# Routing of the first expert layer moved ahead of most shared tiles, a layer norm in two parts, and the split of the base weights moved into the first layer's expert stage

**Profiler page.** The page is one execution under the profiler, slowest core; times in us unless marked ns, Lnnn a source line. Parts: engine busy times, 40 slices in busy tenths (PEclk is TensorE's granted clock), DMA queues, the critical chain, the costliest instruction groups (busy, mean ns, idle before and its releaser), DMA issues.

```text
span 551.6 us, 8880 instructions
## 1 busy us (share of the span) xinstructions
PE 445.1 (81%) x2623; PEld 346.7 (63%) x2624; DVE 311.2 (56%) x707; ACT 252.7 (46%) x556; POOL 198.2 (36%) x194
## 2 busy tenths in 40 slices
PE   3589889888479992168885999759999999999980
PEld 2447657654235551156663878649888889889970
DVE  5876795864212221645665278245777666766650
ACT  2538766535213333022551266545665555566640
POOL 4100000235500003541000100175888888888741
PEclk9969997999879997588998699968999999999995
DMA  6990000069212212399601234544555555565514
GB/s 208 368 382 27 20 19 2 26 243 256 77 57 82 81 59 86 80 215 211 143 0 58 95 135 190 200 172 153 169 164 163 159 150 152 164 173 162 162 20 95
DMA packets 35866, 74.17 MB, mean 134 GB/s; under 512 B 4280, under 2 KB 27840, under 8 KB 35776
## 3 DMA queue, kind: packets, MB, share of 16 engines
q0 software_dynamic: 11568, 44.31, 29.2%
q1 hardware_dynamic: 24272, 29.53, 15.8%
HBM read 56.13 MB, written 18.74 MB: 136 GB/s over the span
## 4 chain that ended last, share of the span: by engine, by line
PE 65%; DVE 14%; issue 8%; ACT 8%; POOL 2%; DMA 1%; POOLq 0%; DVEq 0%; ACTq 0%
PE bank L1212 17%; PE bank L1665 13%; PE bank L1205 10%; PE bank L1459 6%; ACT att L878 4%; PE bank L1656 4%; PE bank L1657 3%; PE bank L1378 2%; PE bank L1611 2%; PE bank L1613 2%; PE bank L1612 2%; PE bank L1280 2%; DVE wB_parts L2106 2%; DVE att L1871 1%; DVE smax L1870 1%
## 5 line engine op out<-in xcount | busy, mean ns | idle before, releaser
L706 POOL TENSOR_TENSOR rstd<-var_eps,minus_half 128x8 f32<-128x8 f32 (+2 forms) x6 | 7.4, 1240 | 162.9 <-DVE var_eps L1810 162.9
L1205 PE MATMUL bank<-ident,rings 128*128 128x128 f32 x150 | 29.1, 303 | 35.3 <-issue 27.5
L796 POOL TENSOR_TENSOR early<-early 128x512 f32<-128x512 f32 (+1 forms) x46 | 52.1, 1156 | 7.6 <-ACT early L1121 7.2
L1665 PE MATMUL bank<-base_down_hi,hidT_hi 128*128 128x320 f32 x161 | 53.5, 332 | 1.2 <-DVE hidT_lo L2271 1.2
L2235 DVE TENSOR_TENSOR early<-bank,proj 128x512 f32<-128x512 f32 (+1 forms) x92 | 52.9, 615 | 2.6 <-PE bank L1657 1.9
L1665 PE MATMUL bank<-base_down_hi,hidT_lo 128*128 128x320 f32 x161 | 49.7, 309 | 0.0
L1665 PE MATMUL bank<-base_down_lo,hidT_hi 128*128 128x320 f32 x161 | 49.7, 309 | 0.0
L1205 PEld LDWEIGHTS bank<-ident,early 128*128 128x128 f32 x241 | 29.0, 146 | 30.3 <-issue 20.1
L1205 PE MATMUL bank<-ident,early 128*128 128x128 f32 x241 | 37.6, 286 | 10.7 <-POOL tile_expert L666 9.1
L788 POOL DMA_INDIRECT sum_rows<-yrow,add_ids x23 | 37.0, 1610 | 24.6 <-DVE yrow L2259 21.2
L1205 PEld LDWEIGHTS bank<-ident,rings 128*128 128x128 f32 x150 | 19.3, 155 | 40.4 <-issue 33.9
(11 more groups left out here) (285 smaller groups left out, 1092.1 us busy)
## 6 DMA issues: line engine op xcount, KB each, us to landing
base_rows<-proj SPq DMA_DIRECT2D x8, 896.0 KB, 3.5
region<-in_L_ffn_gate_B POOLq DMA_DIRECT2D x2, 1792.0 KB, 16.5
region<-in_L_ffn_up_B POOLq DMA_DIRECT2D x2, 1792.0 KB, 33.7
expert_inputs<-yrow SPq DMA_DIRECT2D x2, 1024.0 KB, 9.0
region<-in_L_ffn_gate_w SPq DMA_DIRECT2D x2, 1024.0 KB, 9.0
region<-in_L_ffn_up_w SPq DMA_DIRECT2D x2, 1024.0 KB, 9.9
region<-in_L_ffn_down_w SPq DMA_DIRECT2D x2, 1024.0 KB, 10.9
rings<-expert_inputs SPq DMA_DIRECT2D x16, 128.0 KB, 2.0
```

The source lines that it names most:

```text
L796: pool.tensor_tensor(hid[:, t % 2, lo:hi], act_g[:, t % 2, lo:hi], hid[:, t % 2, lo:hi], ALU.mult).then_inc(hid1_ready, 1)
L1205: ins = pe.transpose(out[0:blk.shape[1], at:at + rows], blk, idt[0:rows, 0:rows])
L1665: ins = pe.matmul(psum[6][:, at:at + R + D], h[:, f, :], w[:, f, at:at + R + D], start=(f == 0 and w is down_hi and h is hidT_hi), stop=(f ...
```

**Timings so far.**

- median of 3 runs: 552.6 us (551.8 to 554.15)
- profiled execution, its own time: 553.84 us
- its span: 551.6 us
- mean granted TensorE clock, share of full speed: 0.913
- PE, DVE, ACT, POOL busy share: 81%, 56%, 46%, 36%
- chain that ended last, by engine: PE 65%, DVE 14%, issue 8%, ACT 8%, POOL 2%, DMA 1%

**Reference program.**

```python
def L0_ffn(hidden, router_w, gate_w, up_w, down_w, shared_gate_w, shared_up_w, shared_down_w):
    x = hidden.reshape(-1, 256)                  # 1024 tokens
    logits = x @ router_w                        # 8 experts
    expert_idx = argmax(logits)
    score = sigmoid(max(logits))
    xs = x * score[:, None]
    for e in range(8):                           # one expert per token
        m = (expert_idx == e)[:, None]
        xe = where(m, xs, 0.0)
        out += where(m, (silu(xe @ gate_w[e]) * (xe @ up_w[e])) @ down_w[e], 0.0)
    shared = silu(x @ shared_gate_w) * (x @ shared_up_w) @ shared_down_w
    return out + shared

def L1_xattn(x, ctx, wq, wk, wv, wo):            # one head of width 256, keys from ctx and x
    ...
def L1_ffn(x, ...):                              # 8 experts, two per token, F = 896
    base_g, base_u = x @ base_gate, x @ base_up  # in fp32 by parts: hi + lo
    ...
x = x + tanh(g_xattn[0]) * L0_xattn(layernorm(x), ctx, ...)
x = x + tanh(g_ffn[0])   * L0_ffn(layernorm(x), ...)
x = x + tanh(g_xattn[1]) * L1_xattn(layernorm(x), ctx, ...)
x = x + tanh(g_ffn[1])   * L1_ffn(layernorm(x), ...)
```

**Modification.** In the shared stage the last pair's input is turned inside step 1, the logits of the last pair follow the down product of tile 1, and the positions follow step 2 (before: step 4). VectorE chooses, sums and writes the slots ahead of its work on tiles 3 to 7, and ScalarE's exponential and its scaling of the rows move up by one step and more. The split of the base weights moves: ScalarE writes `base_hi` ahead of the first row tile of `ffn0` (before: behind the last), GpSimd writes `base_lo` between the scatters and the gathers (before: behind the layer norm and the factor loads). Since those parts then live beside the expert stage's own tiles, `act_g0` and `hid0` get places of their own. The layer norm behind the gathers is done in two parts, tiles 0 to 3 and 4 to 7: the first part's variances are taken after pair 1, and tiles 0 and 1 are normalised and handed to TensorE ahead of the last pair's addition; the loads of the factors `gate_B` and `up_B` on GpSimd's queue come behind the second part's power.

```diff
--- before.py
+++ after.py
@@ -250,6 +250,11 @@
         p1 = proj.carve([P, 2, P])
         p1T = proj.carve([P, 2, P])
         oT = proj.carve([P, KD, 2 * P])
+        proj.at = after_l1T + 4 * D
+        act_g0 = proj.carve([P, 2, F0])
+        hid0 = [proj.carve([P, F0])]
+        proj.at += D
+        hid0.append(proj.carve([P, F0]))
         proj.next_tenants()
         gu_rows = proj.carve([P, 2, 2, F1])
         after_rows = proj.at
@@ -444,9 +449,9 @@
             [("pT00", 0), ("pT01", 1), ("l1T0", 4), ("l1T1", 5), ("pT10", 2), ("pT11", 3), ("l1T2", 6), ("l1T3", 7),
              ("o0", 0), ("o1", 1), ("xnT0", 4), ("xnT1", 0), ("confT", 6), ("logits012", 7), ("gu_0", 1), ("ointT", 3),
              ("xnT2", 4), ("y", 6)]
-            + [("gu_1", 5), ("hT_0", 2), ("y_0", 3)] + [("gu_2", 1), ("hT_1", 6), ("y_1", 7)] + [("xnT3", 0)]
-            + [("gu_3", 5), ("hT_2", 2), ("logits3", 7), ("y_2", 3)] + [("gu_4", 1), ("hT_3", 6), ("y_3", 7)]
-            + [("gu_5", 5), ("hT_4", 2), ("y_4", 3), ("pos", 6)] + [("gu_6", 1), ("hT_5", 6), ("y_5", 7)]
+            + [("gu_1", 5), ("hT_0", 2), ("y_0", 3)] + [("gu_2", 1), ("hT_1", 6), ("xnT3", 0), ("y_1", 7)]
+            + [("logits3", 4)] + [("gu_3", 5), ("hT_2", 2), ("y_2", 3)] + [("pos", 0)] + [("gu_4", 1), ("hT_3", 6), ("y_3", 7)]
+            + [("gu_5", 5), ("hT_4", 2), ("y_4", 3)] + [("gu_6", 1), ("hT_5", 6), ("y_5", 7)]
             + [("gu_7", 5), ("hT_6", 2), ("y_6", 3)] + [("hT_7", 6), ("y_7", 7)])
         FIRST = NT - 2
@@ -745,12 +750,17 @@
             for n in range(NT):
                 scatter(slot0, n)
+            for k in range(KD):
+                pool.wait_ge(base_hi_ready, k + 1)
+                pool.tensor_tensor(base_lo[:, k, :, :], base_gu[:, k, :, :], base_hi[:, k, :, :].bitcast(F32), ALU.subtract
+                                   ).then_inc(base_lo_ready, 1)
             for s in range(2):
                 pool.wait_ge(row_stored[s], 16 + 16 * (TILES0 // 2))
             for n in range(NT):
                 gather(GA, slot0, n)
-            rstd_of(4)
+            rstd_of(4, 0, NT // 2)
+            rstd_of(5, NT // 2)
             for a, name in enumerate(("gate", "up")):
@@ -758,13 +768,8 @@
                     pool.dma_start(wB1[bass.ts(half, R), bass.ts(a, E * F1)].rearrange("r (e f) -> r e f", e=E),
                                    l1f[f"{name}_B"].rearrange("e r f -> r e f")).then_inc(loaded[f"factors1_{name}"], 16)
-            pool.wait_ge(xn1_ready, 2)
-            for k in range(KD):
-                pool.wait_ge(base_hi_ready, k + 1)
-                pool.tensor_tensor(base_lo[:, k, :, :], base_gu[:, k, :, :], base_hi[:, k, :, :].bitcast(F32), ALU.subtract
-                                   ).then_inc(base_lo_ready, 1)
-            rstd_of(5, 0, FIRST)
-            rstd_of(6, FIRST)
+            rstd_of(6, 0, FIRST)
+            rstd_of(7, FIRST)
             pool.wait_ge(xn_ready, 2 * NT)
             for h in range(2):
@@ -935,7 +940,7 @@
             def shared_silu(t):
                 tail0.wait_full(act, f"gu_{t}")
-                act.activation(act_g[:, t % 2, 0:F0], psum[tail0.bank(f"gu_{t}")][:, 0:F0], ACT.Silu).then_inc(act_g_ready, 1)
+                act.activation(act_g0[:, t % 2, :], psum[tail0.bank(f"gu_{t}")][:, 0:F0], ACT.Silu).then_inc(act_g_ready, 1)
             def shared_hidden_T(t):
                 tail0.wait_full(act, f"hT_{t}")
@@ -966,22 +971,22 @@
             shared_silu(0)
             shared_silu(1)
             shared_hidden_T(0)
-            shared_silu(2)
             shared_hidden_T(1)
             input_T0(3)
+            shared_silu(2)
             shared_silu(3)
             shared_hidden_T(2)
+            act.wait_ge(max_ready, 1)
+            act.activation(score[:, :], best[:, 0, :], ACT.Exp, scale=-1.0).then_inc(score_exp_ready, 1)
             shared_silu(4)
             shared_hidden_T(3)
-            act.wait_ge(max_ready, 1)
-            act.activation(score[:, :], best[:, 0, :], ACT.Exp, scale=-1.0).then_inc(score_exp_ready, 1)
+            act.wait_ge(score_ready, 1)
+            scale_rows(range(0, 4))
             shared_silu(5)
             shared_hidden_T(4)
-            act.wait_ge(score_ready, 1)
-            scale_rows(range(0, 4))
+            scale_rows(range(4, NT))
             shared_silu(6)
             shared_hidden_T(5)
-            scale_rows(range(4, NT))
             shared_silu(7)
             shared_hidden_T(6)
             shared_hidden_T(7)
...
@@ -1046,11 +1055,6 @@
                     copy_front1(stage, i, pieces)
                 stage.wait_full(act, "oT", i)
                 stage.empty(copy(oT[:, :, :], psum[0][:, :].rearrange("p (k t) -> p k t", k=KD)), "oT")
-
-            act.wait_ge(loaded["base1"], 16 * 3)
-            ffn0_tail.wait_emptied(act, "gu1")
-            for k in range(KD):
-                copy(base_hi[:, k, :, :], base_gu[:, k, :, :]).then_inc(base_hi_ready, 1)
             copy_front1(attn1_head, 0, [])
             for pair in range(QUADS):
...
@@ -1399,7 +1403,8 @@
             def logits0(p):
                 tail0.wait_emptied(pe, f"xnT{p}")
-                return logits_of(psum[7][:, bass.ds((p % 3) * 2 * E, 2 * E)], router, inputT0, p)
+                bank = tail0.bank("logits012" if p < 3 else "logits3")
+                return logits_of(psum[bank][:, bass.ds((p % 3) * 2 * E, 2 * E)], router, inputT0, p)
             probs_T(tail0, 0, QUADS - 1, 0)
             pe.wait_ge(loaded["l1_weights"], 16 * 4)
@@ -1422,15 +1427,19 @@
             projection(tail0, 0, QUADS - 1)
             tail0.filled(logits0(2), "logits012")
             shared_step(0)
-            shared_step(1)
-            turn_input(tail0, 0, 3)
-            shared_gate_up(3, lambda: shared_hidden_T(2))
+
+            def turns():
+                shared_hidden_T(1)
+                turn_input(tail0, 0, 3)
+
+            shared_gate_up(2, turns)
+            shared_down(1)
             tail0.claim(pe, "logits3")
             tail0.filled(logits0(3), "logits3")
-            shared_down(2)
+            shared_step(2)
+            positions(tail0, 0, NT, 1)
             shared_step(3)
             shared_step(4)
-            positions(tail0, 6, NT, 1)
             shared_step(5)
             shared_step(6)
             shared_hidden_T(7)
...
@@ -1930,7 +1939,7 @@
             def shared_hidden(t):
                 dve.wait_ge(act_g_ready, t + 1)
-                tail0.empty(tt(hid[:, t % 2, 0:F0], act_g[:, t % 2, 0:F0], psum[tail0.bank(f"gu_{t}")][:, F0:2 * F0], ALU.mult),
+                tail0.empty(tt(hid0[t % 2], act_g0[:, t % 2, :], psum[tail0.bank(f"gu_{t}")][:, F0:2 * F0], ALU.mult),
                             f"gu_{t}")
             def shared_result(t):
@@ -1963,9 +1972,8 @@
             shared_result(0)
             shared_hidden(2)
             shared_result(1)
-            shared_hidden(3)
             tail0.wait_full(dve, "logits3")
-            tail0.empty(ts(logits[:, 6 * E:NT * E], psum[7][:, 0:2 * E], 1.0, None, ALU.mult), "logits3")
+            tail0.empty(ts(logits[:, 6 * E:NT * E], psum[4][:, 0:2 * E], 1.0, None, ALU.mult), "logits3")
             for name in ("logits012", "logits3"):
                 tail0.wait_emptied(dve, name)
@@ -2034,17 +2042,18 @@
             choose(lg, 0, chosen[:, NT:2 * NT, :])
             running_sums(NT, 1)
+            shared_hidden(3)
             shared_result(2)
+            slots(tail0, 0, NT, slot0[:, :], 0)
             shared_hidden(4)
             dve.wait_ge(score_exp_ready, 1)
             step.then(ts(score[:, :], score[:, :], 1.0, None, ALU.add))
             dve.reciprocal(score[:, :], score[:, :]).then_inc(score_ready, 1)
             shared_result(3)
             shared_hidden(5)
-            slots(tail0, 6, NT, slot0[:, :], 0)
+            tile_experts(tile_expert[:, 0:TILES0], ET0, EW0)
             shared_result(4)
             shared_hidden(6)
-            tile_experts(tile_expert[:, 0:TILES0], ET0, EW0)
             shared_result(5)
             shared_hidden(7)
             shared_result(6)
...
@@ -2069,6 +2078,9 @@
             hidden_T0(ffn0_tail, "hT1", 0, 6, 1)
+            def tokens1(pair):
+                ts(xn[:, :, :].rearrange("p a d -> p (a d)"), XN[:, bass.ts(pair, 2 * D)], 1.0, None, ALU.mult).then_inc(xn1_ready, 1)
+
             ga = GA.rearrange("p t d -> p (t d)")
             for t in range(NT):
                 tail0.wait_emptied(dve, f"y_{t}")
@@ -2077,15 +2089,21 @@
                 dve.wait_ge(gathered[p], 2 * 16)
                 step.then(stt(X[:, pair], ga[:, pair], gates[:, 1, 0:1], X[:, pair], ALU.mult, ALU.add))
                 row_stats((2 * p, 2 * p + 1))
-
-            def tokens1(pair):
-                ts(xn[:, :, :].rearrange("p a d -> p (a d)"), XN[:, bass.ts(pair, 2 * D)], 1.0, None, ALU.mult).then_inc(xn1_ready, 1)
-
-            def first_tokens():
-                step.settle()
-                tokens1(0)
-
```

(31 more changed lines are left out.)

**Effect.** The kernel now needs 2.4% less time.

| | before | changed |
|---|---|---|
| median of 4 runs | 552.2 us (550.63 to 554.15) | 539.04 us (538.18 to 539.66) |
| ratio, 95% interval | | 0.9759 (0.9724 to 0.9794) |
| profiled execution, its own time | 553.84 us | 538.18 us |
| its span | 551.6 us | 536.0 us |
| mean granted TensorE clock | 0.913 | 0.922 |

The account below looks back on a forecast made before the run. The prediction took TensorE to set the end, idle in two gaps where the change acts. Gains of 5, 4.6 and 3.1 us less 0.5 us made 12.2 us, so 540.4 us, range 535.5 to 546.5.

Parts of the forecast that it names:

- the first gap: TensorE's 6.40 us idle between shared tiles and first expert tile: earlier slots and scatters all but close it, 5 us gained.
- The second gap: TensorE's 20.55 us idle between expert stage and attention: pair 0 normalised before the last pair's addition, 4.6 us gained.
- the blocked operation: VectorE's 3.59 us nmax in the attention, seemingly blocked by GpSimd's base_lo: moving base_lo away brings about 3.1 us back.
- ScalarE's `base_hi` copy: Ahead of the first row copy on ScalarE: its 3.28 us come first; 2 to 3 us of idle time expected to stay.
- time at the lower clock: Behind the first gap: less time at the half clock, counted within the 5 us gained there.
- The subtraction in the expert stage: GpSimd's 7.89 us base_lo now beside VectorE's two short operations per expert tile: a loss of 0.5 us allowed.
- the attention was to bear later factor loads: Factor loads start some 5 us later relative to the attention; its second and third pair should bear it, no loss summed.
- that rival: No gain, about 553 us: base_lo blocks VectorE 7.89 us and later factor loads stall attention 5 us; no separate chance given.

**Why the prediction was right, and which of its steps were not.**

**The main cause of the gain.** The change made the kernel 13.2 us faster (552.2 to 539.04 us, ratio 0.9759), in two halves. The first is the routing ahead of most shared tiles, which closes the idle time ahead of the first expert tile: with the routing alone changed the kernel took 544.33 us where the one before took 550.85 (ratio 0.9869), and with the routing alone put back the idle time was 6.48 us again and 7.4 us of the gain were gone. The second is the stretch from the last expert product to the scores of pair 3, which fell from 81.20 to 74.16 us through the layer norm in two parts together with the moved split, and took 80.18 us with both undone.

The predicted 540.4 us came within 1.4 us, and that is in part luck. By the traces the gains were 6.3 us larger than the sum had them (1.3 in the first gap, 0.7 in the second, 3.2 around the blocked operation, 0.4 in the expert stage, and 0.7 in pair 0's own products, for which there was no term), and a loss of 5.2 us ahead of pair 3 had been put at nothing.

**The first gap, forecast 5 us, measured 6.3.** That slots and scatters come early enough to fill the gap was right: it went from 6.40 to 1.11 us. Two reasons around it were wrong. First, the 3.3 us of ScalarE's `base_hi` copy were expected to keep TensorE idle for 2 to 3 us. The scatters and the first row load still ended so late that the turned rows were ready at 146.87 us and ScalarE was free at 147.24; with the copy put back behind the expert stage only 0.3 us came back. Second, time at the lower clock was expected to shrink. It didn't: the first four expert products took 3.69 us (3.58 before); the granted clock from 148 to 154 us, where they lie now, was 0.72, and from 154 to 160, where they lay before, 0.65. Not in the forecast was that the positions now have a PSUM bank of their own: the stretch from them to the next transpose took 1.5 us before, 0.6 of it idle while VectorE read the shared bank, and takes 1.0 now.

**The second gap, forecast 4.6 us, measured 5.3.** The step, that TensorE can start on pair 0 before the layer norm of the rest is done, was right: pair 0 is normalised while the last pair's rows are still to be added, and the gap is 15.22 us instead of 20.55.

**The blocked operation, forecast 3.1 us, measured 3.4 and another 2.8 behind it.** The forecast was that a tiny VectorE operation was held by GpSimd's subtraction and would be free once that was moved; this was right. The 128x2 scaling of `nmax` took 3.59 us because GpSimd's subtraction ran; with the subtraction moved away it took 0.17 us, and with it put back 3.58. By the Trainium skill, page "SBUF — State Buffer", section "SBUF: two separate sides", VectorE and GpSimd share a port pair as an exclusive lock, held for a whole instruction, which a VectorE operation needs in a two-port mode, or with two SBUF inputs while GpSimd reads SBUF; the trace agrees, in that the operation ended (246.55 us) with the first of the two subtractions (246.51). No trace shows in which mode the operation ran. The sum missed what the wait did to TensorE: 3.85 us of idle time stood ahead of pair 1's 16 products of queries and keys, which then took 6.55 us; without the wait they took 3.72, a difference of 2.8 us. The granted clock while they ran was 0.56 before (247.9 to 254.5 us) and 1.00 now (232.3 to 236.0).

**The subtraction in the expert stage, allowed 0.5 us.** It cost next to nothing: first to last expert product took 55.28 us before and 55.39 with it. But it was hardly put to the test. It ran from 145.84 to 153.74 us, while the stage was filling, and VectorE had one operation in that time, a product with one operand in PSUM, which took its usual 0.42 us.

**The step that failed: the attention was to bear later factor loads.** The forecast that these loads would start some 5 us later relative to the attention was near (4.5 us), but the attention didn't bear it. TensorE was 18.5 us ahead of the kernel before when it came to pair 3, while the factor loads started only 7 us earlier (223.45 against 230.43 us). The 256 KB of context rows for pair 3, on SyncE's queue, share the DMA engines with them; they were issued at 238.79 and landed at 263.6, after 24.8 us. In all seven kernels traced these rows landed 40.1 to 41.2 us after the first factor load was issued, whether they were issued 15 or 26 us after it. They landed behind the factor loads, whose last bytes moved at about 262 us in the changed kernel. TensorE waited 4.03 us, its next 16 products then took 4.77 us instead of 3.72, and 5.2 us of the lead were lost. With the factor loads issued 4.5 us earlier on GpSimd's queue (15.0 instead of 19.4 us behind the start of the last expert product), between the two powers of the layer norm, the wait was gone and the kernel was 4.2 us faster still (534.36 us, ratio 0.9683). The prediction had a stall of 5 us by the later factor loads among its rivals, with the right size, but left it out of the sum; the other half of that rival, VectorE held through the whole subtraction in the expert stage, didn't come.

**Why the parts don't add up one by one.** With the layer norm alone put back the kernel kept its time (ratio 0.9762), with the split alone put back it lost little (0.9808), but with both put back the stretch to pair 3's scores grew by 6.0 us. With one of the two in place, TensorE already reaches pair 3 0.7 to 1.8 us after its rows have landed, and the second has nearly nothing left to win there. Undoing them one at a time would have called each almost worthless.

What stays open: the profiled executions differ by 2.4 us more at their ends than at pair 3's scores (15.6 against 13.2). They were granted different clocks in the first 5.3 us of the dense stage (0.50 before, 0.74 changed), and no run isolates this; the medians, 13.2 us apart, don't show it.

**What to carry to other kernels.**

When a stage is made to start earlier, look at every transfer that it waits for and ask whether its issue moves along: here TensorE came to pair 3 18.5 us earlier, the bulk loads beside it started 7 us earlier, and 4.0 us of the difference became a wait. A tiny VectorE operation that takes microseconds in a timeline points at the GpSimd instruction above it. To price the parts of a change, undo them together as well as one by one, since a shared limit hides each from the other.

**What the runs showed of the hardware.**

- A small transfer beside bulk loads is slowed far beyond its size. In the changed kernel the 256 KB of context rows of pair 2, issued ahead of the factor loads, landed after 2.8 us, and those of pair 3, issued amid them, after 24.8 us; in the kernel before, where both were issued amid the loads, they took 18.2 and 14.6 us. Part of the 24.8 us is SyncE's own queue: 256 KB of value rows for pair 2, issued at 237.1 us, stood ahead, and they landed after 15.6 us. The DMA view of the changed kernel from 238.8 to 258 us, by queue:

```profile
q0 software_dynamic: 567, 3.84, 91.0%
q1 hardware_dynamic: 412, 0.39, 11.0%
```

  SyncE's queue got 412 packets against 567, but 9% of the bytes, as its packets are about 0.95 KB and those of the factor loads 6.8 KB (3.84 MB over 567). By the Trainium skill, page "DMA: Bandwidth & Descriptors", section "Queues, rings and completion order", each DMA engine takes turns between queues by whole packets; the trace agrees from 246 to 258 us, with 349 packets of SyncE's queue and 343 of GpSimd's. Ahead of that it doesn't: from 236 to 243 us SyncE's queue moved no packet at all, though its rows had been issued at 237.1 us, and no run shows why.
- Not every VectorE operation is held by GpSimd. While the subtractions ran, a 128x256 copy from PSUM took its usual 0.42 us and a 128x256 product with one operand in PSUM 0.42 us; the 128x2 scaling from SBUF to SBUF took 3.58 us and the 128x1024 sum with two operands in SBUF 2.03 us instead of 1.29. Size and place alone don't decide it: a 128x2 reciprocal from SBUF to SBUF, under the second subtraction, took its usual 0.15 us.
